# One graph-attention layer on one core: the stages ahead of the first tile rebuilt

## The chip, the core and the metric

The kernel runs on one core of one Trainium2 chip. The metric is device time in microseconds for one launch, the median of several runs. The engines are named as in the profile: PE is TensorE's matmul, PEld its weight load, DVE is VectorE, ACT is ScalarE, POOL is GpSimd and SP is SyncE, which here only issues DMAs.

## What is computed

The reference, cut to what matters (N is 4096, D is 256; `x` is 4096x256, `adj` is 4096x4096, the three weights are 256x256, all in 32-bit floats):

```python
h = jnp.maximum(_layernorm(x, axis=-1), 0.0)
HQ = h @ W_Q
HK = h @ W_K
scores = jnp.einsum('nd,md->nm', HQ, HK)
scores = scores * adj * (1.0 / sqrt(256))
attn = jax.nn.softmax(scores, axis=1)
return x + attn @ (h @ W_V)
```

## The kernel before

The scores are computed as h M h^T with M = W_Q W_K^T, so that M is made once. Every product of 32-bit numbers is made of three 16-bit products: each operand is split into a high and a low half (`_hi`, `_lo`), and high x high, high x low and low x high are added up.

The work has three parts.

*The start.* The 4096 rows of `x` come in 8 groups of 512 rows (4 tiles of 128 rows, `x_rows`, which lie in the buffer `prob`, so the profile calls them prob). W_Q and W_K are transposed on PE against an identity matrix `ident`, copied out of PSUM (`wq_t` by ACT, `wk_t` by DVE), and multiplied (`weight_product`) to M. The largest magnitude of W_V and of M is found per row on DVE (`largest`), over all rows on POOL (`partition_all_reduce`), and DVE makes a power of two of it (`weight_scale`, four dependent one-column instructions) by which `high_weights` (ACT) and `low_weights` (DVE) scale and split the matrices. The row statistics of a group are taken by `stats` (DVE), `std_of` (ACT) and `rstd_of` (DVE), `normalise` (ACT) applies them, `transpose_h` (PE, against `ident`) turns the group into PSUM `ps_g`, and `h_high` (ACT) and `h_low` (DVE) take the maximum with 0 and split it. `project_v` (PE, 24 matmuls) makes V of a group into `ps_o`, `v_high` (ACT) and `v_low` (DVE) split it. `g_tile` (PE, 12 matmuls) makes the left side of one tile's scores, which `g_high` and `g_low` split.

*The group loop.* For the groups g = 0 to 7, PE computes the scores of the first tile against group g (`score_chunk`, six matmuls), transposes group g + 2 and projects V of group g + 1, while DVE and ACT take statistics and split one or two groups ahead.

*The main loop.* For each of the 32 row tiles: 8 score chunks, DVE multiplies by `adj` and keeps the maximum, ACT takes the exponential, both split the result, DMA transposes it, and PE multiplies with V.

Each engine executes its instructions in the order in which its block is written. Across engines semaphores order the work: `ident_ready` releases PE's first transposes, `w_transposed` the two copies, `m_product` marks M in PSUM, `w_max_ready` and `w_gmax_ready` lie before and behind POOL's maximum, and `ht_lo_done` and `v_lo_done` free `ps_g` and `ps_o` again. SP issues the loads in the order x group 0, W_V, W_Q, W_K, x groups 1 to 3, the first `adj` tile (2 MB), x groups 4 to 7, and the second `adj` tile.

Of the kernel before, what the change touches and what calls it, by code (L numbers as in the profile page):

```python
# [8 lines left out]
ALU = mybir.AluOpType  # L9
# [3 lines left out]
ABSMAX = bass.bass_isa.ReduceOp.absmax  # L13

P = 128
BANK = 512
LN_EPS = 1e-5
LOWEST = -3.4e38
TINY = 1e-30
# [9 lines left out]
def gnn_layer(nc, x, adj, w_q, w_k, w_v, out):  # L29
# [6 lines left out]
    DC = D // P  # L36
# [19 lines left out]
    with ctx:  # L56
        def sb(name, shape, dt=F32):
            return ctx.enter_context(nc.sbuf_tensor(name, shape, dt))
# [2 lines left out]
            return ctx.enter_context(nc.semaphore(name))  # L61

        ident = sb("ident", [P, P])
        ln_eps = sb("ln_eps", [P, 1])
        w_in = sb("w_in", [P, 3, DC, D])
        wq_t = sb("wq_t", [P, DC, D])
        wk_t = sb("wk_t", [P, DC, D])
        m_raw = sb("m_raw", [P, DC, D])
        w_max = sb("w_max", [P, 2])
        w_gmax = sb("w_gmax", [P, 2])  # L70
        w_floor = sb("w_floor", [P, 2])
# [44 lines left out]
        adj_loaded = [sem(f"adj_loaded{b}") for b in range(ABUFS)]  # L116
        res_loaded = [sem(f"res_loaded{b}") for b in range(2)]
        stored = sem("stored")
        ident_zero = sem("ident_zero")
        ident_ready = sem("ident_ready")  # L120
        eps_ready = sem("eps_ready")
        w_transposed = sem("w_transposed")
        wq_t_ready = sem("wq_t_ready")
        wk_t_ready = sem("wk_t_ready")
        m_product = sem("m_product")
        m_raw_ready = sem("m_raw_ready")
        w_max_ready = sem("w_max_ready")
        w_gmax_ready = sem("w_gmax_ready")
        w_chain = sem("w_chain")
# [27 lines left out]
        waited_dve = sem("waited_dve")  # L157
        waited_sp = sem("waited_sp")

        block = ctx.enter_context(nc.Block())  # L160

        def lin(i, per, k):
# [15 lines left out]
        @block.sync  # L178
        def _(sp):
            sp.dma_start(x_rows[:, 0], x_groups[0]).then_inc(x_loaded[0], 16)  # L180
            for n, w in enumerate((w_v, w_q, w_k)):
                sp.dma_start(w_in[:, n, :, :], w.rearrange("(c p) n -> p c n", p=P)).then_inc(w_loaded[n], 16)
            for g in range(1, GROUPS):
                sp.dma_start(x_rows[:, g], x_groups[g]).then_inc(x_loaded[g], 16)
                if g == 3:
                    sp.dma_start(prob[:, 0, :], adj_tiles[0]).then_inc(adj_loaded[0], 16)
            sp.dma_start(prob[:, 1, :], adj_tiles[1]).then_inc(adj_loaded[1], 16)
            for t in range(2):
                sp.dma_start(x_out[:, t, :], x_tiles[t]).then_inc(res_loaded[t], 16)
            for b in (2, 3):  # L190

                sp.wait_ge(ht_full, (b - 1) * GROUPS // 2)
                sp.dma_start(prob[:, b, :], adj_tiles[b]).then_inc(adj_loaded[b], 16)

            def await_count(semaphore, count):


                sp.wait_ge(semaphore, count)
                if not isinstance(count, int):
                    sp.sem_inc(waited_sp, 1)  # L200

            def transpose_pair(i, j, q):

                await_count(low_done, lin(i, UNROLL * PAIRS, PAIRS * j + q + 1))
                if not (isinstance(i, int) and UNROLL * i + j == 0):

                    await_count(weighed, lin(i, UNROLL * PAIRS, PAIRS * (j - 1) + q + 1))
                sp.dma_start_transpose(parts_t[:, q].rearrange("p h b n -> p (h b) n"),
                                       parts[:, q].rearrange("p h m -> p (h m)")).then_inc(turned[q], 16)

            def load_adj(i, j):

                row = (UNROLL * i + j) * P
                sp.dma_start(prob[:, j % ABUFS, :], adj[bass.ds(row, P), :]).then_inc(adj_loaded[j % ABUFS], 16)

            for q in range(PAIRS):
                transpose_pair(0, 0, q)

            def tile_turn(i, j, last):
                if not last:  # L220
                    load_adj(i, j + ABUFS)
                if there(j + 1, last):
                    for q in range(PAIRS):
                        transpose_pair(i, j + 1, q)
                t = UNROLL * i + j
                await_count(out_ready, lin(i, UNROLL, j + 1))
                sp.dma_start(out[bass.ds(t * P, P), :], x_out[:, j % 2, :]).then_inc(stored, 16)

                await_count(stored, lin(i, 16 * UNROLL, 16 * (j + 1)))
                if there(j + 2, last):  # L230
                    sp.dma_start(x_out[:, j % 2, :], x[bass.ds((t + 2) * P, P), :]
                                 ).then_inc(res_loaded[j % 2], 16)

            main_turns(sp, tile_turn)

        @block.gpsimd
        def _(pool):
            nc.gpsimd.memset(ln_eps[:], LN_EPS / H_UP ** 2).then_inc(eps_ready, 1)
            nc.gpsimd.memset(ident[:], 0.0).then_inc(ident_zero, 1)
            pool.wait_ge(ident_zero, 1)  # L240
            nc.gpsimd.affine_select(out=ident[:], in_=ident[:], compare_op=ALU.not_equal, fill=1.0, base=0,
                                    pattern=[[-1, P]], channel_multiplier=1).then_inc(ident_ready, 1)

            for n in range(2):
                pool.wait_ge(w_max_ready, n + 1)
                nc.gpsimd.partition_all_reduce(w_gmax[:, n:n + 1], w_max[:, n:n + 1], P, ABSMAX
                                               ).then_inc(w_gmax_ready, 1)

        @block.tensor
        def _(pe):  # L250

            pe.wait_ge(ident_ready, 1)
            for n in range(2):
                pe.wait_ge(w_loaded[n + 1], 16)
                for k in range(DC):
# [86 lines left out]
                    last.then_inc(weighed, 1)  # L342


            transpose_h(0)
            weight_product()
            transpose_h(1)

            pe.wait_ge(w_lo_ready, 1)
            project_v(0)  # L350

            pe.wait_ge(w_lo_ready, 2)
            g_tile(0, 0, ps_s[:, 1, :])
            for g in range(GROUPS):

                pe.wait_ge(ht_lo_done, g + 1)
                score_chunk(0, 0, g)
                if g + 2 < GROUPS:
                    transpose_h(g + 2)
                if g + 1 < GROUPS - LATE_V:  # L360
                    project_v(g + 1)
# [24 lines left out]
        def _(act):  # L386
# [4 lines left out]
                nc.scalar.activation(std[:, tiles], mean_var[:, tiles, 1:2], ACT.Sqrt, bias=ln_eps[:, 0:1],  # L391
                                     scale=1.0 / H_UP ** 2).then_inc(std_ready, 1)

            def normalise(g):

                act.wait_ge(rstd_ready, 2 * (g + 1))
                for b in range(BPC):
                    t = g * BPC + b
                    last = nc.scalar.activation(x_rows[:, g, b, :], x_rows[:, g, b, :], ACT.Identity,  # L399
                                                bias=neg_mean[:, t, :], scale=rstd[:, t, :])  # L400
                last.then_inc(norm_ready, 1)

            def high_weights(n, raw, hi):

# [17 lines left out]
                               ).then_inc(g_hi_done, 1)  # L422


            act.wait_ge(eps_ready, 1)
            nc.scalar.activation(table_warm[:, 0:1], ln_eps[:], ACT.Sqrt)
            std_of(0)
            normalise(0)
            act.wait_ge(w_transposed, 1)
            nc.scalar.copy(wq_t[:].rearrange("p a b -> p (a b)"), ps_o[:, 0, :]).then_inc(wq_t_ready, 1)  # L430
            std_of(1)
            high_weights(0, w_in[:, 0], wv_hi)
            h_high(0)
            normalise(1)
            act.wait_ge(m_product, 1)
            nc.scalar.copy(m_raw[:].rearrange("p a b -> p (a b)"), ps_s[:, 0, 0:2 * D]).then_inc(m_raw_ready, 1)
            std_of(2)
            h_high(1)
            high_weights(1, m_raw[:], m_hi)
            v_high(0)  # L440
            g_high(0, 0, ps_s[:, 1, :])
            normalise(2)
            for g in range(GROUPS):
                if 0 < g < GROUPS - LATE_V:
                    v_high(g)
# [56 lines left out]
        def _(dve):  # L502
# [84 lines left out]
            def low_weights(n, raw, hi, lo):  # L587
# [2 lines left out]
                nc.vector.scalar_tensor_tensor(out=lo[:], in0=raw, scalar=w_up[:, n:n + 1], in1=hi[:],  # L590
                                               op0=ALU.mult, op1=ALU.subtract).then_inc(w_lo_ready, 1)

            stats(0)
            dve.wait_ge(w_loaded[0], 16)
            largest(0, w_in[:, 0])
            rstd_of(0)
            dve.wait_ge(w_transposed, 1)
            nc.vector.tensor_copy(wk_t[:].rearrange("p a b -> p (a b)"), ps_o[:, 1, :]).then_inc(wk_t_ready, 1)
            weight_scale(0)
            nc.vector.tensor_scalar(v_scale[:], w_pow[:, 0:1], 2 / W_TOP / H_UP, None, ALU.mult)  # L600
            stats(1)
            rstd_of(1)
            low_weights(0, w_in[:, 0], wv_hi, wv_lo)
            h_low(0)
            stats(2)
            dve.wait_ge(m_raw_ready, 1)
            largest(1, m_raw[:])
            weight_scale(1)
            h_low(1)
            low_weights(1, m_raw[:], m_hi, m_lo)  # L610
            exp_unit = 2 / W_TOP / H_UP ** 2 / D ** 0.5
            nc.vector.tensor_scalar(exp_scale[:], w_pow[:, 1:2], exp_unit, None, ALU.mult)
            nc.vector.tensor_scalar(neg_exp_scale[:], w_pow[:, 1:2], -exp_unit, None, ALU.mult)
            rstd_of(2)
            v_low(0)
            g_low(0, 0, ps_s[:, 1, :])
            stats(3)
            for g in range(GROUPS):
                if 0 < g < GROUPS - LATE_V:
# [88 lines left out]
```

## Time and profile before

| | us |
|---|---|
| median of 3 runs | 755.58 (755.56 to 756.72) |
| the profiled execution: its span | 757.7 |
| PE busy in it | 725.0 |
| DVE, ACT, POOL busy in it | 405.7, 352.2, 1.5 |
| first score matmul of the first tile starts | 37.15 |
| last matmul ends about | 754.4 |

The profile gives no device time of its own for that execution; its span is 2.1 us above the median of the runs. "Busy" is time in which an engine executes; everything between is a wait. All times in the views below count from the start of the span. In a row of a view the first number is the start, the second the duration of the instruction or of the group of equal instructions, `L278` is a line of the kernel, `out<-in` are its operands, and `[9.91 <-ACT prob L399]` says that the engine sat idle for 9.91 us before it and that ACT's instruction on `prob` at line 399 ended that.

### The profile page before, as it was taken

Reading aid. Unit: us, or ns where it says so; the run is one execution under the profiler, and the core shown is the slowest. Engines: PE = TensorE matmul, PEld = TensorE weight load, DVE = VectorE, ACT = ScalarE, POOL = GpSimd, SP = SyncE. Lnnn points to the kernel's source line nnn. Section 1 sums busy time; section 2 is a strip of 40 time slices with the busy share of each in tenths; the row PEclk is TensorE's granted clock in tenths of the full one; section 3 lists DMA queues with packets and bytes.
Section 4 is the critical chain, followed back from the end, with each engine's and each line's share of the span. In section 5 each row is a group of like instructions: output and inputs, shape, how many; then the busy total and the mean of one; then the engine's idle time right before and its main releaser. Section 6 shows DMA issues by size and latency. Waiting matters only on the chain.

```text
span 757.7 us, 11534 instructions
## 1 busy us (share of the span) xinstructions
PE 725.0 (96%) x4240; PEld 404.4 (53%) x4240; DVE 405.7 (54%) x688; ACT 352.2 (46%) x512; POOL 1.5 (0%) x9
## 2 busy tenths in 40 slices
PE   3499999999999999999999999999999999999996
PEld 2376555555555555555555555555555555555553
DVE  1676655546455465555554555454554555555543
ACT  2467634555533335555433345555433345554342
POOL 0000000000000000000000000000000000000000
PEclk9699999999999999999999999999999999999999
DMA  9433789897788788897878887987878788985557
GB/s 328 171 112 112 152 192 222 213 235 210 209 210 190 176 217 217 219 225 209 210 201 189 189 224 206 230 216 205 214 192 185 200 223 212 233 206 114 96 114 125
DMA packets 285121, 147.82 MB, mean 195 GB/s; under 512 B 267953, under 2 KB 281009, under 8 KB 281009
## 3 DMA queue, kind: packets, MB, share of 16 engines
q1 hardware_dynamic: 285104, 147.61, 77.8%
q8 instruction: 10, 0.16, 0.1%
q14 instruction: 7, 0.05, 0.0%
HBM read 76.28 MB, written 4.19 MB: 106 GB/s over the span
## 4 chain that ended last, share of the span: by engine, by line
PE 90%; DVE 3%; issue 3%; ACT 2%; DMA 1%; POOL 0%; POOLq 0%; DVEq 0%; ACTq 0%
PE ps_s L321 43%; PE ps_o L337 28%; PE ps_o L339 14%; PE ps_g L303 3%; PE ps_o L293 2%; DVE v_hl L534 1%; DMA parts_t<-parts 1%; PE ps_g L278 1%; DVE bn L507 1%; ACT prob L468 1%; ACT prob L399 1%; DVE prob L560 0%; DVE ht_lo L527 0%; ACT parts L476 0%; ACT ht_hi L410 0%
## 5 line engine op out<-in xcount | busy, mean ns | idle before, releaser
L337 PE MATMUL ps_o<-v_hl,parts_t 128*128 128x512 f16 x1024 | 346.0, 379 | 2.5 <-DMA parts_t<-parts 2.5
L339 PE MATMUL ps_o<-v_hl,parts_t 128*128 128x256 f16 x1024 | 279.1, 273 | 0.0
L566 DVE TENSOR_TENSOR parts<-prob,parts 128x1024 f16<-128x1024 f32 x128 | 156.8, 1225 | 158.4 <-ACT parts L476 158.4
L560 DVE CUSTOM_DVE_ANT_0 prob<-ps_s,prob,p_max 128x1024 f32<-128x1024 f32 x96 | 123.0, 1281 | 145.5 <-PE ps_s L321 145.5
L321 PE MATMUL ps_s<-ht_hi,g_hi 128*128 128x512 f16 x512 | 194.5, 380 | 3.2 <-DVE g_lo L540 2.1
L321 PE MATMUL ps_s<-ht_lo,g_hi 128*128 128x512 f16 x512 | 194.6, 380 | 0.0
L321 PE MATMUL ps_s<-ht_hi,g_lo 128*128 128x512 f16 x512 | 194.6, 380 | 0.0
L462 ACT ACTIVATE exp_bias<-p_max,neg_exp_scale 128x1 f32<-128x1 f32 x32 | 9.4, 294 | 347.0 <-DVE p_max L560 347.0
L337 PEld LDWEIGHTS ps_o<-v_hl,parts_t 128*128 128x128 f16 x1024 | 100.2, 98 | 120.4 <-DMA parts_t<-parts 3.3
L468 ACT ACTIVATE prob<-prob,exp_bias,exp_scale 128x1024 f32<-128x1024 f32 x128 | 158.7, 1240 | 1.1
L476 ACT CAST parts<-prob 128x1024 f16<-128x1024 f32 x128 | 133.8, 1045 | 6.2
L339 PEld LDWEIGHTS ps_o<-v_hl,parts_t 128*128 128x128 f16 x1024 | 100.2, 98 | 34.0
L321 PEld LDWEIGHTS ps_s<-ht_hi,g_hi 128*128 128x128 f16 x512 | 50.1, 98 | 63.3 <-issue 2.5
L321 PEld LDWEIGHTS ps_s<-ht_hi,g_lo 128*128 128x128 f16 x512 | 50.2, 98 | 60.7 <-issue 0.6
L321 PEld LDWEIGHTS ps_s<-ht_lo,g_hi 128*128 128x128 f16 x512 | 50.1, 98 | 33.8 <-issue 0.3
L560 DVE CUSTOM_DVE_ANT_0 prob<-ps_s,prob 128x1024 f32<-128x1024 f32 x32 | 39.0, 1217 | 0.0
L468 ACT ACTIVATION_READ_ACCUMULATOR prob<-prob,exp_bias,exp_scale 128x1 f32 x128 | 23.9, 187 | 0.0
L303 PE MATMUL ps_g<-ht_hi,m_lo 128*128 (+1 forms) x124 | 22.3, 219 | 0.0
L303 PE MATMUL ps_g<-ht_hi,m_hi 128*128 (+1 forms) x124 | 22.3, 219 | 0.0
L303 PE MATMUL ps_g<-ht_lo,m_hi 128*128 (+1 forms) x124 | 22.3, 219 | 0.0
L645 DVE SCALAR_TENSOR_TENSOR x_out<-ps_o,o_scale,x_out 128x256 f32<-128x256 f32 x32 | 15.5, 484 | 10.3 <-PE ps_o L339 7.9
L293 PE MATMUL ps_o<-wv_hi,ht_hi 128*128 128x256 f16 x64 | 18.5, 288 | 1.9 <-DVE v_hl L534 1.9
(67 smaller groups left out, 274.3 us busy)
## 6 DMA issues: line engine op xcount, KB each, us to landing
prob<-in_adj_dram SPq DMA_DIRECT2D x32, 2048.0 KB, 7.9
prob<-in_x_dram SPq DMA_DIRECT2D x8, 512.0 KB, 9.2
x_out<-in_x_dram SPq DMA_DIRECT2D x32, 128.0 KB, 2.1
out_dram<-x_out SPq DMA_DIRECT2D x32, 128.0 KB, 2.4
parts_t<-parts SPq DMA_TRANSPOSE x128, 4.5
w_in<-in_L_gnn_W_V_dram SPq DMA_DIRECT2D x1, 256.0 KB, 3.8
w_in<-in_L_gnn_W_Q_dram SPq DMA_DIRECT2D x1, 256.0 KB, 6.0
w_in<-in_L_gnn_W_K_dram SPq DMA_DIRECT2D x1, 256.0 KB, 6.4
```

What stands on the lines that cost most here:

```text
L278: last = nc.tensor.transpose(ps_g[:, d, b * P:(b + 1) * P], x_rows[:, g, b, d * P:(d + 1) * P], ident[:])
L293: last = nc.tensor.matmul(dst, h[:, d, rows], w[:, d, :], start=(d == 0 and n == 0), stop=(d == DC - 1 and n == 2))
L303: last = nc.tensor.matmul(bank[:, e * P:(e + 1) * P], m[:, d, e * P:(e + 1) * P], h[:, d, bass.ds(col, P)], start=(d == 0 and n == 0), sto ...
L321: last = nc.tensor.matmul(dst, g[:, b, d, :], h[:, d, cols], start=(d == 0 and n == 0), stop=(d == DC - 1 and n == 2))
L337: nc.tensor.matmul(ps_o[:, j % 2, :], parts_t[:, q, 0, col, :], v_hl[:, m, :], start=(m == 0), stop=False)
L339: last = nc.tensor.matmul(ps_o[:, j % 2, 0:D], parts_t[:, q, 1, col, :], v_hl[:, m, 0:D], start=False, stop=(m == TILES - 1))
L462: nc.scalar.mul(exp_bias[:, j % 2:j % 2 + 1], p_max[:, j % 2, PAIRS - 1:PAIRS], neg_exp_scale[:, 0:1]).then_inc(bias_ready, 1)
L468: nc.scalar.activation(v, v, ACT.Exp, bias=exp_bias[:, j % 2:j % 2 + 1], scale=exp_scale[:, 0:1], accum_out=p_sum[:, j % 2, q:q + 1]).then ...
L476: nc.scalar.copy(parts[:, q, 0, :], prob[:, j % ABUFS, q * PAIR:(q + 1) * PAIR]).then_inc(high_done, 1)
L560: nc.vector.tensor_tensor_reduce(out=v, in0=ps_s[:, q % 2, :], in1=v, scale=1.0, scalar=start, op0=ALU.mult, op1=ALU.max, accum_out=p_max[ ...
L566: nc.vector.tensor_tensor(parts[:, q, 1, :], prob[:, j % ABUFS, q * PAIR:(q + 1) * PAIR], parts[:, q, 0, :], ALU.subtract).then_inc(low_do ...
L645: nc.vector.scalar_tensor_tensor(out=x_out[:, b, :], in0=ps_o[:, b, D:2 * D], scalar=o_scale[:, b:b + 1], in1=x_out[:, b, :], op0=ALU.mult ...
```

## The change

Five things change, all ahead of the main loop.

1. The identity matrix: POOL's memset and `affine_select` go. DVE makes a row 0, 1, ..., 31 by doubling (`ramp`), transposes it within blocks of 32x32 (`lane`), and compares the two in four blocks of 32x32 on the diagonal.
2. POOL calls `partition_all_reduce` once on a constant (`pool_warm`), ahead of the two calls on the weights.
3. W_Q and W_K are loaded from ACT's queue, as ACT's first instructions; SP keeps W_V. M is no longer copied to `m_raw`; `largest`, `high_weights` and `low_weights` read it from PSUM.
4. The order on PE: `weight_product` ahead of `transpose_h(0)`, and `g_tile` ahead of `project_v(0)`.
5. The orders on ACT and DVE: see the rows below.

```diff
+        m_product_out = ps_s[:, 0, 0:DC * D].rearrange("p (c n) -> p c n", c=DC)
...
             sp.dma_start(x_rows[:, 0], x_groups[0]).then_inc(x_loaded[0], 16)
-            for n, w in enumerate((w_v, w_q, w_k)):
-                sp.dma_start(w_in[:, n, :, :], w.rearrange("(c p) n -> p c n", p=P)).then_inc(w_loaded[n], 16)
+            sp.dma_start(w_in[:, 0, :, :], w_v.rearrange("(c p) n -> p c n", p=P)).then_inc(w_loaded[0], 16)
...
-            nc.gpsimd.memset(ident[:], 0.0).then_inc(ident_zero, 1)
-            pool.wait_ge(ident_zero, 1)
-            nc.gpsimd.affine_select(out=ident[:], in_=ident[:], compare_op=ALU.not_equal, fill=1.0, base=0,
-                                    pattern=[[-1, P]], channel_multiplier=1).then_inc(ident_ready, 1)
+            nc.gpsimd.memset(pool_warm[:, 0:1], 0.0).then_inc(pool_ready, 1)
+            pool.wait_ge(pool_ready, 1)
+            nc.gpsimd.partition_all_reduce(pool_warm[:, 1:2], pool_warm[:, 0:1], P, ABSMAX)
...
-            transpose_h(0)
             weight_product()
+            transpose_h(0)
             transpose_h(1)
-
-            pe.wait_ge(w_lo_ready, 1)
-            project_v(0)
 
             pe.wait_ge(w_lo_ready, 2)
             g_tile(0, 0, ps_s[:, 1, :])
+            project_v(0)
...
+            for n, w in enumerate((w_q, w_k)):
+                act.dma_start(w_in[:, n + 1, :, :], w.rearrange("(c p) n -> p c n", p=P)
+                              ).then_inc(w_loaded[n + 1], 16)
...
+            def identity():
+
+                nc.vector.memset(ramp[:, 0:1], 0.0).then_inc(ident_step, 1)
+                nc.vector.memset(ident[:], 0.0)
+                filled = 1
+                while filled < LANES:
+                    dve.wait_ge(ident_step, filled.bit_length())
+                    nc.vector.tensor_scalar(ramp[:, filled:2 * filled], ramp[:, 0:filled], float(filled), None,
+                                            ALU.add).then_inc(ident_step, 1)
+                    filled *= 2
+                steps = filled.bit_length()
+                dve.wait_ge(ident_step, steps)
+                nc.vector.transpose(lane[:], ramp[:]).then_inc(ident_step, 1)
+                dve.wait_ge(ident_step, steps + 1)
+                for q in range(P // LANES):
+                    own = slice(q * LANES, (q + 1) * LANES)
+                    nc.vector.tensor_tensor(ident[own, own], ramp[own, :], lane[own, :],
+                                            ALU.is_equal).then_inc(ident_ready, 1)
```

What stands in DVE's row from behind `wk_t`'s copy up to the first group's low half, before (`L577` to `L584` are `weight_scale`, `L590` is `low_weights`, `L527` is `h_low`, `L507` and `L511` are `stats`):

```order
L598 COPY wk_t<-ps_o 128x512
L577 TENSOR_SCALAR w_floor<-w_gmax 128x1
L579 TENSOR_SCALAR w_pow<-w_floor 128x1
L582 RECIPROCAL w_inv<-w_pow 128x1
L584 TENSOR_SCALAR w_up<-w_inv 128x1
L600 TENSOR_SCALAR v_scale<-w_pow 128x1
L507 BN_STATS bn<-prob 128x6 x4
L511 BN_AGGR mean_var<-bn 128x2 x4
L517 RECIPROCAL rstd<-std 128x4
L519 SCALAR_TENSOR_TENSOR neg_mean<-mean_var,rstd 128x4
L590 SCALAR_TENSOR_TENSOR wv_lo<-w_in,w_up,wv_hi 128x512
L527 SCALAR_TENSOR_TENSOR ht_lo<-ps_g,ht_hi 128x2x512
```

And now the same place:

```order
L622 COPY wk_t<-ps_o 128x512
L511 BN_STATS bn<-prob 128x6 x4
L515 BN_AGGR mean_var<-bn 128x2 x4
L521 RECIPROCAL rstd<-std 128x4
L523 SCALAR_TENSOR_TENSOR neg_mean<-mean_var,rstd 128x4
L574 TENSOR_REDUCE w_max<-ps_s 128x1
L581 TENSOR_SCALAR w_floor<-w_gmax 128x1
L583 TENSOR_SCALAR w_pow<-w_floor 128x1
L586 RECIPROCAL w_inv<-w_pow 128x1
L588 TENSOR_SCALAR w_up<-w_inv 128x1
L628 TENSOR_SCALAR v_scale<-w_pow 128x1
```

The second group's statistics and M's maximum moved ahead of the wait for POOL's first result; behind `v_scale` now follow the second `weight_scale`, `low_weights` for W_V and `h_low`.

ACT's row from its start, before (`L399` is `normalise`, `L430` the copy of `wq_t`, `L406` `high_weights`, `L410` `h_high`, `L436` the copy of M):

```order
L426 ACTIVATE table_warm<-ln_eps 128x1
L391 ACTIVATE std<-mean_var,ln_eps 128x4
L399 ACTIVATE prob<-prob,neg_mean,rstd 128x256 x4
L430 COPY wq_t<-ps_o 128x512
L391 ACTIVATE std<-mean_var,ln_eps 128x4
L406 ACTIVATE wv_hi<-w_in,w_up 128x512
L410 ACTIVATE ht_hi<-ps_g 128x2x512
L399 ACTIVATE prob<-prob,neg_mean,rstd 128x256 x4
L436 COPY m_raw<-ps_s 128x512
L391 ACTIVATE std<-mean_var,ln_eps 128x4
L410 ACTIVATE ht_hi<-ps_g 128x2x512
L406 ACTIVATE m_hi<-m_raw,w_up 128x512
```

And now:

```order
L431 ACTIVATE table_warm<-ln_eps 128x1
L392 ACTIVATE std<-mean_var,ln_eps 128x4
L400 ACTIVATE prob<-prob,neg_mean,rstd 128x256 x2
L435 COPY wq_t<-ps_o 128x512
L400 ACTIVATE prob<-prob,neg_mean,rstd 128x256 x2
L392 ACTIVATE std<-mean_var,ln_eps 128x4
L400 ACTIVATE prob<-prob,neg_mean,rstd 128x256 x4
L408 ACTIVATE wv_hi<-w_in,w_up 128x512
L412 ACTIVATE ht_hi<-ps_g 128x2x512
L408 ACTIVATE m_hi<-ps_s,w_up 128x512
L412 ACTIVATE ht_hi<-ps_g 128x2x512
L392 ACTIVATE std<-mean_var,ln_eps 128x4
```

The copy of `wq_t` stands between the two halves of the first normalisation, the second group is normalised ahead of everything that waits for POOL, and the copy of M is gone. Further on in this row, `v_high(0)` moved from ahead of `g_high` and `normalise(2)` to behind both. The group loop and the main loop are as before on every engine.

## Rows read from the trace of the kernel before

**Rows 1.** The page: the chain that ended last, share of the span by engine.
```profile
PE 90%; DVE 3%; issue 3%; ACT 2%; DMA 1%; POOL 0%; POOLq 0%; DVEq 0%; ACTq 0%
```

**Rows 2.** Busy time by stage: length, engines, granted clock, DMA share, GB/s.
```profile
0.00:37.15 37.15, 13.19 (x68) 11.01 (x69) 14.53 (x51) 13.37 (x25) 1.47 (x9) 0.82 0.71 254
...
87.20:757.70 670.50, 664.69 (x3843) 360.93 (x3840) 354.39 (x558) 302.82 (x432) 0.00 (x0) 1.00 0.82 198
```

**Rows 3.** The chain that ended last, 0 to 40 us: start, duration, what.
```profile
1.22 10.38 issue
...
12.14 8.98 issue
21.12 0.42 POOL w_gmax L246
```

**Rows 4.** PE in order of time, 11 to 47 us.
```profile
11.94 1.97 PE L257 MATMUL ps_o<-ident,w_in 128*128 128x128 f32 x8 [11.94 <-POOL ident L241]
...
15.41 2.49 PE L266 MATMUL ps_s<-wk_t,wq_t 128*128 128x256 f32 x8
27.81 1.97 PE L278 MATMUL ps_g<-ident,prob 128*128 128x128 f32 x8 [9.91 <-ACT prob L399]
29.57 0.42 PE L293 MATMUL ps_o<-wv_hi,ht_hi 128*128 128x256 f16 x1
...
34.21 0.22 PE L303 MATMUL ps_s<-ht_hi,m_hi 128*128 128x128 f16 x1
...
37.15 0.58 PE L321 MATMUL ps_s<-ht_hi,g_hi 128*128 128x512 f16 x1 [2.11 <-DVE g_lo L540]
...
46.44 0.27 PE L293 MATMUL ps_o<-wv_hi,ht_hi 128*128 128x256 f16 x1 [0.53 <-DVE v_hl L534]
```

**Rows 5.** DVE in order of time, 4 to 47 us.
```profile
4.33 1.41 DVE L507 BATCH_NORM_STATS2 bn<-prob 128x6 f32<-128x256 f32 x4 [4.33 <-DMA prob<-in_x_dram]
...
5.93 0.65 DVE L570 TENSOR_REDUCE w_max<-w_in 128x1 f32<-128x512 f32 x1
...
13.94 0.69 DVE L598 COPY wk_t<-ps_o 128x512 f32<-128x512 f32 x1 [7.08 <-PE ps_o L257]
21.56 0.15 DVE L577 TENSOR_SCALAR w_floor<-w_gmax 128x1 f32<-128x1 f32 x1 [6.93 <-POOL w_gmax L246]
...
22.27 1.40 DVE L507 BATCH_NORM_STATS2 bn<-prob 128x6 f32<-128x256 f32 x4
...
25.83 1.23 DVE L527 SCALAR_TENSOR_TENSOR ht_lo<-ps_g,ht_hi 128x1024 f16<-128x1024 f32 x1 [0.16 <-ACT ht_hi L410]
...
45.06 1.22 DVE L534 TENSOR_TENSOR v_hl<-ps_o,v_hl 128x1024 f16<-128x1024 f32 x1 [1.63 <-ACT v_hl L415]
```

**Rows 6.** ACT in order of time, 6 to 26 us.
```profile
6.90 2.07 ACT L399 ACTIVATE prob<-prob,neg_mean,rstd 128x256 f32<-128x256 f32 x4 [0.55 <-DVE neg_mean L519]
...
24.18 0.71 ACT L406 ACTIVATE wv_hi<-w_in,w_up 128x512 f16<-128x512 f32 x1
24.80 1.00 ACT L410 ACTIVATE ht_hi<-ps_g 128x1024 f16<-128x1024 f32 x1
```

**Rows 7.** SP's DMA issues in order of time, 2 to 5 us.
```profile
2.29 0.47 SPq L182 DMA_DIRECT2D w_in<-in_L_gnn_W_K_dram  x1
2.80 1.81 SPq L184 DMA_DIRECT2D prob<-in_x_dram  x3
```

**Rows 8.** DMA issues from 2.5 to 3.2 us, with us to landing.
```profile
prob<-in_x_dram SPq DMA_DIRECT2D x1, 512.0 KB, 7.4
w_in<-in_L_gnn_W_K_dram SPq DMA_DIRECT2D x1, 256.0 KB, 6.4
```

**Rows 9.** Busy time and granted clock in two short stretches, columns as in rows 2.
```profile
33.50:34.00 0.50, 0.50 (x6) 0.40 (x5) 0.00 (x0) 0.00 (x0) 0.00 (x0) 0.82 0.00 0
...
40.00:41.00 1.00, 1.00 (x9) 0.99 (x8) 0.93 (x6) 0.00 (x0) 0.00 (x0) 0.75 0.00 0
```

**Rows 10.** POOL's one wait on another engine, 0 to 40 us: us, times, longest.
```profile
POOL w_gmax L246 <- DVE w_max L570: 7.8, 1, 7.8
```

More of the change, by code:

```diff
@@ L16 @@
 BANK = 512
+LANES = 32
 LN_EPS = 1e-5
@@ L63, in gnn_layer @@
         ident = sb("ident", [P, P])
+        ramp = sb("ramp", [P, LANES])
+        lane = sb("lane", [P, LANES])
+        pool_warm = sb("pool_warm", [P, 2])
         ln_eps = sb("ln_eps", [P, 1])
@@ L67, in gnn_layer @@
         wk_t = sb("wk_t", [P, DC, D])
-        m_raw = sb("m_raw", [P, DC, D])
         w_max = sb("w_max", [P, 2])
@@ L118, in gnn_layer @@
         stored = sem("stored")
-        ident_zero = sem("ident_zero")
+        ident_step = sem("ident_step")
+        pool_ready = sem("pool_ready")
         ident_ready = sem("ident_ready")
@@ L125, in gnn_layer @@
         m_product = sem("m_product")
-        m_raw_ready = sem("m_raw_ready")
         w_max_ready = sem("w_max_ready")
@@ L250, in _ @@
         def _(pe):
-            pe.wait_ge(ident_ready, 1)
+            pe.wait_ge(ident_ready, P // LANES)
             for n in range(2):
@@ L342, in weigh_values @@
                     last.then_inc(weighed, 1)
+            weight_product()
             transpose_h(0)
-            weight_product()
             transpose_h(1)
-            pe.wait_ge(w_lo_ready, 1)
-            project_v(0)
             pe.wait_ge(w_lo_ready, 2)
             g_tile(0, 0, ps_s[:, 1, :])
+            project_v(0)
             for g in range(GROUPS):
@@ L392, in std_of, with normalise @@
                                      scale=1.0 / H_UP ** 2).then_inc(std_ready, 1)
-            def normalise(g):
+            def normalise(g, tiles=range(BPC)):
                 act.wait_ge(rstd_ready, 2 * (g + 1))
-                for b in range(BPC):
+                for b in tiles:
                     t = g * BPC + b
@@ L400, in normalise @@
                                                 bias=neg_mean[:, t, :], scale=rstd[:, t, :])
-                last.then_inc(norm_ready, 1)
+                if b == BPC - 1:
+                    last.then_inc(norm_ready, 1)
             def high_weights(n, raw, hi):
@@ L427, in _ @@
             std_of(0)
-            normalise(0)
+            normalise(0, range(0, BPC // 2))
             act.wait_ge(w_transposed, 1)
             nc.scalar.copy(wq_t[:].rearrange("p a b -> p (a b)"), ps_o[:, 0, :]).then_inc(wq_t_ready, 1)
+            normalise(0, range(BPC // 2, BPC))
             std_of(1)
+            normalise(1)
             high_weights(0, w_in[:, 0], wv_hi)
             h_high(0)
-            normalise(1)
-            act.wait_ge(m_product, 1)
-            nc.scalar.copy(m_raw[:].rearrange("p a b -> p (a b)"), ps_s[:, 0, 0:2 * D]).then_inc(m_raw_ready, 1)
+            high_weights(1, m_product_out, m_hi)
+            h_high(1)
             std_of(2)
-            h_high(1)
-            high_weights(1, m_raw[:], m_hi)
-            v_high(0)
             g_high(0, 0, ps_s[:, 1, :])
             normalise(2)
+            v_high(0)
             for g in range(GROUPS):
@@ L591, in low_weights @@
                                                op0=ALU.mult, op1=ALU.subtract).then_inc(w_lo_ready, 1)
+            def identity():
[15 more added lines that the diff above has]
+                                            ALU.is_equal).then_inc(ident_ready, 1)
+            identity()
             stats(0)
+            rstd_of(0)
             dve.wait_ge(w_loaded[0], 16)
             largest(0, w_in[:, 0])
-            rstd_of(0)
             dve.wait_ge(w_transposed, 1)
             nc.vector.tensor_copy(wk_t[:].rearrange("p a b -> p (a b)"), ps_o[:, 1, :]).then_inc(wk_t_ready, 1)
+            stats(1)
+            rstd_of(1)
+            dve.wait_ge(m_product, 1)
+            largest(1, m_product_out)
             weight_scale(0)
             nc.vector.tensor_scalar(v_scale[:], w_pow[:, 0:1], 2 / W_TOP / H_UP, None, ALU.mult)
-            stats(1)
-            rstd_of(1)
+            weight_scale(1)
             low_weights(0, w_in[:, 0], wv_hi, wv_lo)
             h_low(0)
[L605 to L610, printed above, removed]
+            low_weights(1, m_product_out, m_hi, m_lo)
             exp_unit = 2 / W_TOP / H_UP ** 2 / D ** 0.5
@@ L613, in _ @@
             nc.vector.tensor_scalar(neg_exp_scale[:], w_pow[:, 1:2], -exp_unit, None, ALU.mult)
+            stats(2)
+            h_low(1)
             rstd_of(2)
+            g_low(0, 0, ps_s[:, 1, :])
             v_low(0)
-            g_low(0, 0, ps_s[:, 1, :])
             stats(3)
```

## The prediction

> **What bounds the kernel now.** I read the page first. Its chain of waits is PE for 90% of the span [rows 1], so PE sets the time; the question is when it is kept from working. The table by stage answers: from 87.20 us on PE is busy 664.69 of 670.50 us at full granted clock, but in the first 37.15 us only 13.19 [rows 2]. Nothing that the change touches lies behind the group loop, so each microsecond by which the group loop starts and runs earlier comes off the end, if the loops keep their pace.
>
> Next the chain of the first 40 us. Two stretches carry it: 10.38 us of "issue" ahead of POOL's `affine_select`, and 8.98 us ahead of POOL's first `partition_all_reduce`, which runs from 21.12 for 0.42 us [rows 3]. The inputs of both were ready, so this is POOL making itself ready, once for each of the two functions. The first holds PE's first matmul until 11.94 [rows 4]. The second holds DVE until 21.56, and since DVE's order puts the second group's statistics behind that wait (22.27), PE sits idle 9.91 us until 27.81 [rows 4, 5]. Then come transposes, 24 matmuls for V, 12 for the first tile's left side, a wait of 2.11 us for `g_lo`, and the scores at 37.15. V's matmuls start 0.21 us apart (256 columns), which is 1.2 GHz; the granted clock rises at about 33.65 (0.82 is the mean of the half microsecond there), 5.8 us after PE took up work at 27.81, and a second time in 40 to 41 us, about 3.3 us after 37.15 [rows 4, 9]. The 8 transposes of 11.94 run at the same 0.22 us pace as those of 27.81 (1.97 us both), so I take everything up to the scores at the 1.2 GHz pace until the clock rises.
>
> **The new start, step by step** (times of the span; each "by" is a duration of a row).
>
> *Identity.* 13 small DVE instructions, none of which the trace shows. Nearest rows: four of `weight_scale` and `v_scale` take 0.71 us together (21.56 to 22.27, [rows 5]), some 0.15 each with 0.04 of handing over. 13 of them are 2.3 us; bounds are 13 x 0.15 with nothing between, 2.0, and 13 x 0.35 (a quarter of the 1.41 of four statistics instructions, which are larger) 4.6. From 0.7 us on it ends at 3.0 (2.7 to 5.3). Cover: x group 0 lands only at 4.33 [rows 5], so it costs nothing; without cover, 2.3.
>
> *Weights.* W_K was issued at 2.29 and landed 6.4 later, at 8.7; hidden then behind POOL, not now [rows 7, 8]. Now W_Q and W_K are issued from 0.7 on beside x group 0. DMA moved 254 GB/s at a 0.71 share, 358 when busy [rows 2], so these 512 KB are 1.5 us; if they share evenly with x group 0, all three land near 4.33 + 1.5 = 5.8. Bounds: 5.1 and 8.7. ACT's table load slips by the two issues, 1 us by SP's rows, and is still done before its first input.
>
> *First group.* x at 5.8; statistics 1.6 (4.33 to 5.93) and 0.95 until the scale is there (5.93 to 6.90) [rows 5, 6]: 8.3. DVE: W_V's maximum 0.65, 8.9, `wk_t` 0.69, 9.6. PE's transposes 5.8 to 7.7. ACT: two of four normalisations 1.0, `wq_t` some 0.6: 9.9. Product 2.49: 12.3. Transposes of group 0: 14.2, normalised long since.
>
> *Second group.* x group 1 was issued at 2.80 and landed 7.4 later, at 10.2 [rows 7, 8]; the same bytes are ahead of it, so again 10.2. Statistics 1.65 and 0.7: 12.5. Then M's maximum 0.65: 13.2. ACT normalises group 1 from 12.5 to 14.5 (2.07, [rows 6]).
>
> *POOL.* One making-ready instead of two: 1.22 + 10.38 = 11.6 (by the second one's 8.98, 10.2), the constant's call 0.42, W_V's call 0.42: 12.4. So DVE's own order, not POOL, releases `weight_scale(0)` at 13.2; w_up at 13.9, the second by 14.7 (POOL's second call is hidden behind the first four).
>
> The Trainium skill (GPSIMD Engine Reference, Instruction dispatch) puts the load at a first call at about 6 us. The rows' 8.98 and 10.38 disagree; by 6 us POOL would be ready at 8.0 and the sum would be the same, since DVE comes at 13.2.
>
> *To the scores.* ACT splits W_V at 14.5 (0.6 apart), group 0 to 16.1 (1.0) [rows 6]; DVE `h_low` 1.2, 17.3 [rows 5]; PE transposes group 1 to 19.3 (1.97), `g_tile` 12 x 0.107 at 1.2 GHz to 20.6 and V's 24 x 0.213 to 25.7 at that pace [rows 4]. PE works without a break from 17.3; a rise of the clock 3.3 to 5.8 us later (20.6 to 23.1) makes V's end 23.2 to 24.4. `g_lo` is ready: `h_high` 20.3, `h_low` 21.5, scale 21.8, `g_low` 22.2. But `v_high(0)` now stands behind `normalise(2)`, 21.9 to 23.9. I take V split from 24.3, scores from 24.3, against 37.15: 12.9 earlier.
>
> *What is given back.* In the group loop `project_v(2)` started at 46.44, released by `v_lo` [rows 4, 5]. What leads there now, from 24.3: `v_high` 0.95, `v_low` 1.2, statistics of group 3 1.65 (now behind `v_low(0)`, and ACT's `std_of(3)` stands ahead of `h_high(2)`), 0.35, `h_high` 1.0, `normalise(3)` 2.0, `v_high` 0.95, `v_low` 1.2, with 0.4 of hand-overs: 9.7, so 34.0. 46.44 - 34.1 = 12.3. The 1.3 us that before lost to the low clock at 37 to 40 us and the 2.11 us wait vanish, but DVE and ACT take their room, so the 12.9 becomes 12.3, not more. Behind this point all orders are the same and every input has landed, so the 12.3 goes to the end.
>
> Sum: span 757.7 - 12.3 = 745.4; the span lies 2.1 above the median, so 755.58 - 12.3 = 743.3 us.
>
> **Its spread.** If the clock stays at 1.2 GHz until V is done (25.7), 1.4 less is saved: 744.7. If W_K lands at 8.7 as before, the transposes end 10.7, product 13.9, M's maximum 14.6, and since group 1's statistics then wait behind `wk_t` (11.4), `normalise(1)` ends 15.7: 1.2 later than 14.5, 744.5. Both: 745.9. The other way, if x group 1 lands early, POOL's 12.4 still holds w_up to 13.1 against the 14.5 at which ACT is free: at most 1.4 more, 741.9.
>
> **Rivals.**
> *The weights come no earlier* (1 in 8, and inside my range): the DMA engines are already busy from 2.5 us on, share 0.71 over the whole stretch [rows 2]. 744.5, as worked out. The Trainium skill says this (DMA: Bandwidth & Descriptors, Issuing engines are not separate DMA queues): other issuing engines save only the issue time. The trace agrees so far: W_K took 6.4 us to land behind the others [rows 8].
> *The constant's call does not make POOL ready for the real one* (6 in 100): the real call pays 8.98 again, ready 21.5 as before; w_up 22.2, W_V split from 22.2 instead of 14.5, 7.7 later: 4.6 saved, 751.0. For it: both functions paid in the trace. Against: the second `partition_all_reduce` of before waited 7.8 us for DVE's maximum and for no making-ready of its own [rows 10].
> *Slower* (3 in 100): the clock. PE's short waits in the group loop (now about 1.4 us ahead of `transpose_h(3)` and 0.9 ahead of `project_v(2)`) bring it to 1.2 GHz again and again. Before it fell once there, behind the 2.11 us wait at 37.15, and rose in 40 to 41. By the pace of rows 4 a group has 4.9 us of PE work at 2.4 GHz (24 x 0.107, 6 x 0.213, and half of 1.97) and 9.8 at 1.2; with the wait of 0.53 at 46.44 its period is 5.4 now, so 4.4 are lost per group. Three groups eat up the 12.3; with four of the six that remain it is 760.9. Against: the wait of 0.53 did no harm, the last fall came behind one of 2.11, and two waits are not six.
> *No change* (2 in 100): the group loop must wait for something of fixed time, such as the second `adj` tile. It is among the first loads, and no row of the start waits for it.
>
> **Numbers.** The forecast with its spread has 0.89, the dead constant call 0.06, no change 0.02, slower 0.03. The likeliest is 743.3 us; the range is 741.7 to 746.3, from the early bound to both mishaps together, and leaves out about 2 in 10 with what I did not think of. A difference of 0.2% (1.5 us) is about what a measurement of this kernel can tell from none. Faster 0.95, same 0.02, slower 0.03.
>
> **What would show it.** Of the changed kernel: the identity's last comparison ends before x group 0 lands; POOL has one long "issue" and the first real call within 0.5 us of 12; PE's first matmul near 5.8; `w_floor` near 13.2, behind DVE's own maximum and not behind POOL; first score matmul at 24 to 26; clock up between 20.6 and 24; `project_v(2)` near 34; the main loop's PE share as before. I am wrong if POOL's real call comes at 20, if the weights land after 9, or if the low clock shows in the group loop.

## The result, and the profile after

The changed kernel takes 747.22 us (746.84 to 747.87, 4 runs) against 756.15 (755.56 to 756.95, 4 runs): ratio 0.988, interval 0.9863 to 0.9898, 8.9 us saved. The forecast was 743.3 with a range of 741.7 to 746.3, so the measured time lies 0.9 us above the range. Yet the profiled execution of the changed kernel has a span of 745.6, where 745.4 was forecast.

PE, in order of time, of the changed kernel (against [rows 4]):

```profile
6.00 1.08 PE L260 MATMUL ps_o<-ident,w_in 128*128 128x128 f32 x4 [6.00 <-DMA w_in<-in_L_gnn_W_Q_dram]
...
10.24 3.78 PE L269 MATMUL ps_s<-wk_t,wq_t 128*128 128x256 f32 x8 [1.43 <-ACT wq_t L435]
...
18.45 1.94 PE L281 MATMUL ps_g<-ident,prob 128*128 128x128 f32 x8 [3.25 <-DVE ht_lo L531]
...
24.03 0.38 PE L324 MATMUL ps_s<-ht_hi,g_hi 128*128 128x512 f16 x1
...
34.34 0.27 PE L296 MATMUL ps_o<-wv_hi,ht_hi 128*128 128x256 f16 x1 [0.85 <-DVE v_hl L538]
```

DVE (against [rows 5]):

```profile
6.17 1.41 DVE L511 BATCH_NORM_STATS2 bn<-prob 128x6 f32<-128x256 f32 x4 [3.19 <-DMA prob<-in_x_dram]
...
14.06 0.69 DVE L574 TENSOR_REDUCE w_max<-ps_s 128x1 f32<-128x512 f32 x1 [1.95 <-PE ps_s L269]
14.67 0.14 DVE L581 TENSOR_SCALAR w_floor<-w_gmax 128x1 f32<-128x1 f32 x1
...
17.08 1.22 DVE L531 SCALAR_TENSOR_TENSOR ht_lo<-ps_g,ht_hi 128x1024 f16<-128x1024 f32 x1 [0.16 <-ACT ht_hi L412]
```

POOL (against [rows 3]):

```profile
0.98 0.35 POOL L245 PARTITION_ALL_REDUCE pool_warm<-pool_warm  x1
9.28 0.36 POOL L249 PARTITION_ALL_REDUCE w_gmax<-w_max  x1 [7.94 <-DVE w_max L574]
```

The table by stage, columns as in [rows 2]:

```profile
0.00:24.03 24.03, 12.74 (x68) 10.61 (x69) 15.00 (x61) 11.48 (x22) 1.39 (x9) 0.93 0.98 332
75.10:745.60 670.50, 664.70 (x3843) 360.96 (x3840) 354.54 (x558) 302.78 (x432) 0.00 (x0) 1.00 0.82 198
```

The reader is to see three things. The main loop is 670.50 us long in both kernels, so all of the gain is in the start. The scores start at 24.03 and `project_v(2)` at 34.34, where 24.3 and 34.1 were forecast. And POOL has no long stretch of "issue" any more, not even one: the call on the constant runs at 0.98.

### The profile page after: what moved, and what is told of

The parts are those of the page before. It is cut to its first block, busy times and chain, and to the rows that moved or that the text cites. A ratio compares the mean times of both kernels' runs of the same rounds, so it can differ in the third digit from the quotient of the medians.

```text
span 745.6 us, 11541 instructions
## 1 busy us (share of the span) xinstructions
PE 723.2 (97%) x4240; PEld 403.2 (54%) x4240; DVE 407.5 (55%) x700; ACT 351.7 (47%) x511; POOL 1.4 (0%) x9
## 4 chain that ended last, share of the span: by engine, by line
PE 91%; DVE 4%; ACT 3%; DMA 2%; issue 0%; DVEq 0%; ACTq 0%
PE ps_s L324 43%; PE ps_o L340 29%; PE ps_o L342 15%; PE ps_g L306 3%; PE ps_o L296 1%; DVE v_hl L538 1%; DMA parts_t<-parts 1%; DVE ht_lo L531 1%; DMA prob<-in_x_dram 1%; DVE bn L511 1%; ACT prob L400 1%; ACT prob L472 1%; ACT ht_hi L412 1%; PE ps_s L269 1%; DVE prob L564 0%; ACT parts L480 0%
## 5 line engine op out<-in xcount | busy, mean ns | idle before, releaser
L669 DVE SCALAR_TENSOR_TENSOR x_out<-ps_o,o_scale,x_out 128x256 f32<-128x256 f32 x32 | 15.5, 484 | 10.3 <-PE ps_o L342 7.9
```

What stands on the lines that cost most here:

```text
L669: nc.vector.scalar_tensor_tensor(out=x_out[:, b, :], in0=ps_o[:, b, D:2 * D], scalar=o_scale[:, b:b + 1], in1=x_out[:, b, :], op0=ALU.mult ...
```

## The experiments

Runs that were made together share one chip and the same runs of before; between such groups the times shift by about a microsecond, so the ratios to before are compared first. Intervals are 95% intervals.

**The kernel before, again.**

> The kernel before, unchanged, to learn how its span and its time belong together. Theory A: the profiled execution of before was an unusually long one. The changed kernel shows a span 1.8 us BELOW its time in each of four runs, so before's own runs should show spans of about 754.0 to 755.2 beside times of 755.6 to 757, and a new profile a span near 754, not 757.7; the 3.5 us between lie in the start, in POOL's two stretches of issue (10.38 and 8.98 us), the only things there of no fixed length. Theory B: before's span is always about 757.7, 2 us above its time, and the two kernels differ in what lies around the span; then the changed kernel really gives 3.3 us back outside the span.

Measured: 755.84 us (754.85 to 757.07, 12 runs). In each run the span is 1.8 us below the time (754.0 beside 755.78), as in the changed kernel (745.6 beside 747.37). So theory A is right about the span, and theory B is out. Of the 29 runs of before that were made together here, none has a span above 756.7; of the 26 that were made with the later experiments, two have one above 757.7 (758.5 and 759.6). The execution in the profile was an unusually long one, but not unheard of. PE of this execution:

```profile
26.97 1.97 PE L278 MATMUL ps_g<-ident,prob 128*128 128x128 f32 x8 [9.06 <-ACT prob L399]
...
35.05 0.38 PE L321 MATMUL ps_s<-ht_hi,g_hi 128*128 128x512 f16 x1 [2.11 <-DVE g_lo L540]
...
42.70 0.27 PE L293 MATMUL ps_o<-wv_hi,ht_hi 128*128 128x256 f16 x1 [0.53 <-DVE v_hl L534]
```

Its POOL and its clock from 30 to 31 us (columns as in [rows 2]):

```profile
20.28 0.41 POOL L246 PARTITION_ALL_REDUCE w_gmax<-w_max  x1 [8.38 <-issue]
```

```profile
30.00:31.00 1.00, 1.00 (x10) 0.86 (x8) 0.97 (x1) 0.61 (x1) 0.00 (x0) 0.87 0.00 0
```

`project_v(2)` starts at 42.70, not 46.44 [rows 4]: 3.74 us, the whole difference of the spans (757.7 - 754.0). Of it 0.84 is POOL (20.28 against 21.12 [rows 3]); so far the expectation was right. The rest, 2.9, is PE's clock, where it was wrong: 1.26 up to the scores and 1.64 behind them. Here the clock rises in 30 to 31 us, 3.3 us after PE took up work at 26.97; in the profile that I read it rose 5.8 us after (33.65 from 27.81) and fell again behind the same wait of 2.11 us (0.58 against 0.38 for the score's first matmul). Why it rose late and fell in one execution and not in the other, no run shows.

**The constant's call left out.** The three lines of POOL's block that fill `pool_warm`, wait for it and call on it go.

> The changed kernel without POOL's call on a constant. POOL's configuration instruction still stands ahead of the wait for the maximum. Theory A (the configuration itself makes POOL ready, and the constant's call is not needed): first real call still within 0.2 us of W_V's maximum at 9.2, time as the changed kernel, 747.2 within 0.7. Theory B (the first call pays 8 to 10 us, the constant's call hides it): real call ends at 18 to 19.5 instead of 9.6, w_up at 19 to 20.3 instead of 15.4, time 4 to 5 us longer, 751 to 752.

Measured: 746.74 us, ratio 0.9874 (0.9854 to 0.9894). Theory A: the first real call runs as soon as its input is there, without a call before it.

```profile
9.14 0.36 POOL L246 PARTITION_ALL_REDUCE w_gmax<-w_max  x1 [8.31 <-DVE w_max L571]
```

**An unused `affine_select` put in.** A memset of its scratch tile, not shown, stands ahead of it.

```diff
+            nc.gpsimd.affine_select(out=pool_mask[:], in_=pool_mask[:], compare_op=ALU.not_equal, fill=1.0, base=0,
+                                    pattern=[[-1, P]], channel_multiplier=1)
             nc.gpsimd.partition_all_reduce(pool_warm[:, 1:2], pool_warm[:, 0:1], P, ABSMAX)
```

> The changed kernel with an affine_select on a scratch tile, read by nobody, ahead of POOL's call on the constant. Theory A (POOL pays for changing from one function to the other, whoever uses the result, and pays nothing for partition_all_reduce alone): affine_select near 11.6, the constant's call near 20 to 21, w_gmax for W_V near 21, all behind it 6 us later than in the changed kernel, 752.5 to 754. Theory B (the two waits of before were waits for DMA or memory traffic at that time): no stretch of issue over 3 us, time as the changed kernel.

Measured: 755.09 us (12 runs), ratio 0.9971 (0.9955 to 0.9986), 7.9 more than the changed kernel by the medians and 6.0 by the spans of the two profiled executions (751.6 against 745.6). One of the 12 runs took 2199.81 us, which nothing on record explains; without it the median is 755.03. POOL:

```profile
11.61 0.28 POOL L247 TENSOR_SCALAR_AFFINE_SELECT pool_mask<-pool_mask 128x128 f32<-128x128 f32 x1 [10.62 <-issue]
19.84 0.41 POOL L249 PARTITION_ALL_REDUCE pool_warm<-pool_warm  x1 [7.95 <-issue]
20.17 0.76 POOL L253 PARTITION_ALL_REDUCE w_gmax<-w_max  x2
```

Theory A in its mechanism: POOL pays 10.6 us for going to `affine_select` and 8 for coming back, and nothing for `partition_all_reduce` alone, and PE's second transposes start 6.0 us later (24.43 against 18.45). The median is 1.1 us above the 754 that A allowed; the rest of the difference is not accounted for. Moving one small function off POOL removed both waits.

**The identity alone.** The kernel before with `identity()` on DVE and POOL's memset and `affine_select` gone; nothing else.

> The kernel before with only the identity matrix moved to VectorE, so that POOL has one function instead of two; orders, loads and the copy of M as before. If the whole gain is the second making-ready of POOL: PE's first matmul near 8.8 (W_K lands at 8.7), w_gmax for W_V by 12.4 at the latest, scores 8 to 9.5 us earlier than before, time 746.5 to 748.5, nearly all of the change. If the orders matter as much: scores only 5 to 7 us earlier, 749 to 751.

Measured: 744.24 us (742.13 to 747.8, 6 runs), ratio 0.9847 (0.9819 to 0.9875). By its median it is faster than either expectation, and faster than the changed kernel by 3.0 us: the smallest part of the change does at least as much as all of it. That it does more is not shown by this run alone, as its interval overlaps that of the changed kernel (0.9863 to 0.9898) and three of its six runs took 746.1 to 747.8, about as long. Its DVE and PE:

```profile
8.78 0.14 DVE L576 TENSOR_SCALAR w_floor<-w_gmax 128x1 f32<-128x1 f32 x1
```

```profile
21.51 0.38 PE L320 MATMUL ps_s<-ht_hi,g_hi 128*128 128x512 f16 x1 [1.20 <-DVE g_lo L539]
...
29.16 0.27 PE L292 MATMUL ps_o<-wv_hi,ht_hi 128*128 128x256 f16 x1 [0.53 <-DVE v_hl L533]
```

`w_floor` comes 5.9 us before that of the changed kernel (8.78 against 14.67), because it doesn't stand behind M's product, and `project_v(2)` 5.2 before (29.16 against 34.34). The three runs with a mean granted clock of 1.000 took 742.1 to 742.4, the three with 0.995 to 0.998 took 746.1 to 747.8.

**W_Q and W_K back on SP's queue.**

> The changed kernel with W_Q and W_K back on SP's queue behind W_V. Then x group 0 should land at 4.3 again instead of 6.1 and W_K at 8.7 instead of 7.7. Theory A (the two queues share the same engines, nothing is gained but the issue time): PE's product starts at about 11.3 instead of 10.24, time 0.5 to 1.2 us longer than the changed kernel. Theory B (x group 0's later landing cost as much as the weights gained): the time is the same within 0.4 us.

Measured: 747.22 us (745.68 to 748.39, 6 runs), ratio 0.9876 (0.9856 to 0.9897). Theory B in its number. x group 0 lands at 4.3 instead of 6.1; W_Q at 6.4 instead of 6.0 and W_K at 7.8 as against 7.7, and the product starts at 9.82 instead of 10.24, earlier, not later. So in this kernel the second queue brings W_K no earlier and x group 0 1.8 us later. The Trainium skill (DMA: Bandwidth & Descriptors, Issuing engines are not separate DMA queues) says that the loads of all issuing engines share the same 16 DMA engines and interleave. These landing times agree.

**The early half of the orders undone.** PE transposes group 0 ahead of the product, ACT and DVE split W_V and group 0 as before.

```diff
-            weight_product()
             transpose_h(0)
+            weight_product()
```

> The changed kernel with the early half of the new orders undone: PE transposes group 0 ahead of the product, ACT splits W_V and group 0 ahead of the second normalisation, DVE makes W_V's scale ahead of the second group's statistics. Theory A (the 3 us by which the changed kernel is slower than the identity alone come from W_V's scale having to wait for M's product): first half h_low ends near 14.5 instead of 18.3, project_v(2) 3 to 4 us earlier, 743.5 to 744.5 us. Theory B (they come from the late half, with v_high(0) behind normalise(2)): less than 1 us better, 746.3 to 747.

Measured: 746.95 us (746.07 to 747.19, 6 runs), ratio 0.9858 (0.9833 to 0.9883). By its own time 0.3 better, by the ratio 1.7, since before, made with it, ran at 756.66; either way less than theory A's 3 us.

```profile
19.42 0.29 PE L306 MATMUL ps_s<-ht_hi,m_hi 128*128 128x128 f16 x1 [2.54 <-DVE m_lo L593]
...
33.87 0.27 PE L296 MATMUL ps_o<-wv_hi,ht_hi 128*128 128x256 f16 x1 [0.85 <-DVE v_hl L537]
```

```profile
21.00 1.19 DVE L530 SCALAR_TENSOR_TENSOR ht_lo<-ps_g,ht_hi 128x1024 f16<-128x1024 f32 x1
```

The second transposes come at 15.73 instead of 18.45, but `g_tile`, which still stands ahead of `project_v(0)`, waits 2.54 us for M's low half, and V waits with it. The last row is the second group's `h_low`: DVE comes to it, and to the third group's statistics ahead of it (19.41), only behind M's low half.

**The late half undone.** `project_v(0)` ahead of `g_tile`, `v_high(0)` ahead of `g_high` and `normalise(2)`.

> The changed kernel with the late half of the new orders undone: project_v(0) ahead of g_tile, v_high(0) ahead of g_high and normalise(2), v_low(0) ahead of g_low. Theory A (early half to blame): from the second transposes (18.45) to project_v(2) it now takes 14.1 to 15 instead of 15.9, so at most 1 to 1.8 us better, 745.5 to 746.5. Theory B (late half to blame): 3 us better, 744.2.

Measured: 747.4 us (746.9 to 749.99, 6 runs), ratio 0.9875 (0.9848 to 0.9902): nothing, so both theories miss. V now starts at 19.41 instead of 21.41, but the clock falls within its first microsecond, and its 24 matmuls take 4.3 us instead of 2.6. Then the scores wait 2.11 us for `g_lo` and start at 26.64 instead of 24.03. The clock behind V's start:

```profile
20.00:21.00 1.00, 1.00 (x7) 0.69 (x6) 1.00 (x7) 0.87 (x2) 0.00 (x0) 0.50 1.10 349
```

**Both halves undone, and a third part with them.** All orders of before come back. That is more than the two halves: on DVE the third group's statistics and the second group's `h_low` also move ahead of M's split, and on ACT `std_of(2)` and `h_high(1)` do. Neither half alone had moved these.

> The changed kernel with both halves of the new orders undone; what is left of the change is the identity on VectorE, the constant's call, W_Q and W_K from ACT's queue, and M read from PSUM. Each half undone alone gave 0.3 us better and 0.2 worse. Theory A (the two halves hinder each other: with g_tile ahead of project_v(0), V waits for M's split and PE's clock falls in that wait; with the early half in place, W_V's scale is late): both undone give what neither does alone, score chunk 0 near 21.5 to 23, 743 to 744.5 us, as the identity alone (744.2). Theory B (the 3 us come from the loads and x group 0 landing at 6.1 instead of 4.3): 746.5 to 747.2.

Measured: 742.99 us (742.29 to 744.42, 5 runs), ratio 0.981 (0.9787 to 0.9833). Theory A in its number: 4.2 us faster than the changed kernel by their own times, where the halves alone gave 0.3 and -0.2. The two intervals (0.9787 to 0.9833 and the change's 0.9863 to 0.9898) don't touch, so the new orders as a whole cost time. W_Q and W_K still come from ACT's queue here, and x group 0 lands at 5.6, so the loads are not the cause. PE's second transposes at 15.40 and V at 16.34 stand against 18.45 and 21.41.

```profile
17.94 1.21 DVE L531 SCALAR_TENSOR_TENSOR ht_lo<-ps_g,ht_hi 128x1024 f16<-128x1024 f32 x1
```

That the two halves hinder each other, as theory A has it, is not shown, because of the third part. With the early half alone undone DVE is busy with the third group's statistics and the second `h_low` from 19.41 to 22.2, ahead of `g_low`; here both are over by 19.2. With the late half undone as well, the scores would have had to wait for that `g_low`. That may be a good part of what neither half alone gave. No run separates it.

**PE kept at work on the identity alone.** 14 transposes of `ident` into an unused bank before the weights land.

> The kernel before with the identity on VectorE (as in the earlier run of 742.1 to 747.8 us) and 14 more transposes of the identity into an unused PSUM bank between its completion at 3.0 and the weights' landing at 6.2. Theory A (the spread of that kernel, 5.7 us, and part of before's, is the phase in which PE's clock rises): PE is at 2.4 GHz before group 0 is transposed, the product takes 1.8 instead of 3.0, granted clock 0.998 or more in nearly every run, spread under 2 us, median 741.5 to 743. Theory B (the spread has another source, such as DMA landing times): median and spread as without, 744.2.

Measured: 744.24 us (741.13 to 747.26, 6 runs), ratio 0.9827 (0.9795 to 0.986). Theory B for median and spread. The product did shorten, to 2.3 us, but behind it PE still waited, 3.1 us in the profiled run. The spread goes with the clock all the same: the three runs with a mean granted clock of 1.000 took 741.1 to 743.2, the three with 0.993 to 0.995 took 745.3 to 747.3. Landing times differ too: W_Q came at 7.4 here and at 6.1 with the identity alone, though the loads are the same. Neither cause is excluded; what the filling did not do is keep the clock up.

**A new order, and the same with PE filled.** Built on the identity alone: M read from PSUM; on ACT W_V's split ahead of `std_of(1)`, and `normalise(2)` cut into four and laid into waits; on DVE `low_weights(0)` and `rstd_of(2)` moved into waits; on PE, for the first group,

```diff
+                if g == 0:
+                    transpose_h(2)
+                    project_v(1)
+                    score_chunk(0, 0, 0)
+                    continue
```

> A version meant to beat both: identity on VectorE, no call on a constant, weights on SP's queue, M read from PSUM, the orders of before but with W_V's split on ACT ahead of std_of(1), low_weights(0) in DVE's wait for it, rstd_of(2) in DVE's wait for POOL, normalise(2) cut into four and laid into ACT's waits, and on PE transposes of group 2 and V of group 1 ahead of the first score chunk. If the waits of the start bind: project_v(2) at 27.5 to 28.2 instead of 29.2, profiled span 739 to 739.5, median 741 to 743. If the group loop gives it back: 744.

Measured: 741.73 us (741.09 to 742.66, 5 runs), ratio 0.9788 (0.9766 to 0.981). The median is as expected. The profiled execution is not: its span (740.8) is 1.3 us above the 739.5 expected and `project_v(2)` starts at 29.55 instead of 27.5 to 28.2. Its W_Q landed at 7.75, 1.7 later than with the identity alone.

> The kernel e10 with PE filled: 12 transposes of the identity ahead of the weights, 8 behind the product. If a pause of PE behind the product (1.2 to 3.1 us by run) is what decides whether the clock falls before V of group 0, then the granted clock is 0.998 or more in all runs, spread under 2 us, median 1 to 2 us below e10. If landing times of the loads make the spread, as with e10.

Measured: 741.0 us (740.76 to 741.53, 5 runs), ratio 0.9784 (0.9762 to 0.9805). The spread falls from 1.6 to 0.8 us; the median gains 0.7, less than expected, and the intervals of the two overlap, so a gain by the filling is not shown. The new order alone had already brought the spread from 5.7 to 1.6 us, with a granted clock of 1.000 in all its runs. And the run with 0.997 here, which is the profiled one, took 740.88, no longer than the others, though group 1's V took 4.0 us in it instead of 2.6: such a fall of the clock need not cost time. Both kernels beat the changed kernel and before; the last is 16 us below the 757.21 of before that was made with it.

## Why the prediction was wrong

Taken by its steps, in the order of the text:

- *Identity*: ends at 3.0, hidden. Right.
- *Weights*: 6.0 and 7.7 for W_Q and W_K, where both were put at 5.8, and x group 0 at 6.1 as against 5.8. That three loads would land together was wrong: the second of the pair comes 1.7 us behind the first.
- *First group*: the product runs from 10.24 as against 9.9, but is 3.78 us long and not 2.49. That row of before was taken after 3.5 us of uninterrupted work, part of it at the higher clock; now PE comes to the product with breaks (0.61 and 1.43 us) and runs it at the 1.2 GHz pace throughout (in the last experiment the same eight matmuls took 1.89). Mis-sized by 1.3 us, so that `w_floor` comes at 14.67 instead of 13.2. It comes behind DVE's own maximum, as forecast, but the maximum waits 1.95 us for the product and not for the second group, whose statistics began at 9.70, as soon as `wk_t` was copied. The granted clock of the profile is no witness here: it shows 1.00 up to 20 us before and up to 17.9 us in the changed kernel.
- *POOL*: the mechanism missed. I took the first stretch of "issue" to be paid by whichever function comes first, and kept 10.38 us. Nothing is paid at all: `partition_all_reduce` runs at 0.98 without a wait, and only the change to `affine_select` and back costs. It did not alter the sum, because DVE came later than POOL in my account too, but it would have told me that the constant's call buys nothing.
- *To the scores*: second transposes 18.45 against 17.3; the clock rises at 21.3, 2.9 us after PE took up work at 18.45 (forecast 3.3 to 5.8 us after 17.3); scores at 24.03 against 24.3. The 1.2 us lost on the way came back because the clock rose in time for the whole of V, of which I had let only a part run at 2.4 GHz. So part of the fit is two errors that cancel.
- *What is given back*: from the scores to `project_v(2)` it takes 10.3 us, where 9.7 was added up; `project_v(2)` at 34.34 against 34.1 (the terms give 34.0; the 34.1 of the next line is a slip of 0.1).
- *The sum*: this is the step that failed. "46.44 - 34.1 = 12.3" and "the span lies 2.1 above the median, so 755.58 - 12.3". The 2.1 were read as a constant offset. In truth a span lies 1.8 us below its time, as in every run here, and the profiled execution was some 3.9 us slower than the median. Of these, 3.74 lay ahead of `project_v(2)`, inside the stretch that the change rebuilds, so the term took them for a gain. From the ordinary execution the term is 42.70 - 34.34 = 8.4, and 755.84 - 8.4 = 747.4, against 747.22 measured. It also corrects what is given back: the scores come 11.0 us earlier (35.05 - 24.03), `project_v(2)` 8.4, so 2.7 us go back in the group loop and not 0.6.

Two warnings stood in the table before the forecast: the profiled span lay above every time shown, and the row at 37.15 showed a fall of the clock that cost more than a microsecond. I gave the clock a spread after the change and none before it. Both mishaps together, by the prediction's own sum, make 745.9 and not the 746.3 of the range; the measured time is above either. Of the rivals, "the weights come no earlier" was right in that the second queue buys nothing, but not in its 744.5 us. The case that decided, a profile of before that is not its median, was not among them.

What the change is worth by parts: the identity gives the gain (11.7 us by itself, 744.24 against 755.98), the constant's call and the second queue nothing (each taken out of the changed kernel by itself), and the new orders cost 4.2 us. With the old orders, the kernel that has the constant's call, the second queue and M read from PSUM took 742.99 and the one with none of the three 744.24, and their intervals overlap. Reading M from PSUM was in no run by itself. The rows show the price of the orders at these places. In the early half, W_V's scale stands behind M's product and maximum, so `h_low(0)` ends at 18.3 instead of 14.6 (13.41 + 1.23 with both halves undone). In the late half, V waits for M's split once the first is lifted (2.54 us with the early half undone). And the third group's statistics and the second `h_low` stand behind M's split. I take it that while one holds, the others are covered, and that so neither half undone alone gives much; the runs fit this, but do not separate the three. How much of the rest of the 4.2 us is the clock's phase stays open: the run with the late half alone undone ran most of V at 1.2 GHz, and no run held the clock fixed.

## What to carry to other kernels

Before a profiled execution is made the base of a sum, set its span beside the spans or times of other runs; where it is longer than all of them, find where, and take that out. If a small serial start is to be shortened, first remove the one cause alone and measure: orders that are made for the old waits and changed together with them can hide a loss of a third of what the one cause gives (4.2 of 11.7 us here). And read which wait ends last after the cause is gone: here the scale of W_V, whose input POOL had ready at 9.6 us, was made to wait until 14.7 for an unrelated product.

## What the runs showed of the hardware

- GpSimd: 10.6 us to go to `affine_select` (three traces) and 7.95 to 9.23 to come back to `partition_all_reduce`, whether the result is used or not; none for the latter alone (0.98 us after the start). The Trainium skill (GPSIMD Engine Reference, Instruction dispatch) gives about 6 us for the first call to a freshly loaded kernel. The traces disagree with it as a price of every first call: here it is more where a change is needed, and nothing where it isn't.
- TensorE's clock goes with 4 to 5 us of this start from run to run: the kernel with the identity alone took 742.1 to 742.4 at a mean granted clock of 1.000 and 746.1 to 747.8 at 0.995 to 0.998. No trace shows one of the longer runs of that kernel. A wait of 2.11 us was followed by a fall in one execution and not in another of the same kernel.
- Loads on another queue delay the first load of this one: x group 0 landed at 6.1 with W_Q and W_K on ACT's queue, at 4.3 without.
